# Last layer: the sums of the exponentials, one round of matmuls a unit, and a longer addition ahead of it

**Profile.** How to read it: one execution, slowest core, us unless ns; L and a number is a source line. 1 busy time by engine, 2 the same in 40 slices (tenths; PEclk the granted TensorE clock), 3 DMA queues, 4 the chain that set the end, 5 groups by cost and what they waited for, 6 DMA issues and landing times.

```text
span 2022.8 us, 32995 instructions
## 1 busy us (share of the span) xinstructions
PE 1672.9 (83%) x11132; PEld 947.7 (47%) x11132; DVE 1399.9 (69%) x2442; ACT 1034.4 (51%) x1531; POOL 714.4 (35%) x334
## 2 busy tenths in 40 slices
PE   5999899699999886676767776777577899999996
PEld 3666566456666542243434333343333344444443
DVE  3666665356565532899999999999622877777762
ACT  3566556356666622455555455555323655555541
POOL 3000050052434001476766766666502332222220
PEclk8999999789999987788788888787668999999997
DMA  3101041011121003101101011010000000000000
GB/s 101 47 32 43 33 127 47 16 55 70 46 80 41 16 0 85 31 1 36 30 8 36 4 32 36 4 32 21 1 0 1 30 16 16 15 15 15 0 0 5
DMA packets 20698, 62.10 MB, mean 31 GB/s; under 512 B 3397, under 2 KB 10614, under 8 KB 20600
## 3 DMA queue, kind: packets, MB, share of 16 engines
q1 hardware_dynamic: 17576, 53.50, 7.8%
q0 software_dynamic: 3024, 7.40, 1.4%
HBM read 48.38 MB, written 12.52 MB: 30 GB/s over the span
## 4 chain that ended last, share of the span: by engine, by line
PE 60%; issue 15%; DVE 15%; ACT 5%; POOL 2%; DMA 1%; DVEq 1%; SPq 0%; ACTq 0%; POOLq 0%
PE TR L801 8%; PE PS L924 8%; PE PS L785 7%; DVE m L2118 5%; PE PS L1108 4%; PE PO L819 4%; PE PM L951 4%; PE PO L951 4%; PE PS L753 3%; PE PS L1325 2%; DVE VV L2122 2%; DVE ACC L2122 2%; PE PS L748 2%; PE PM L1313 2%; PE PS L965 1%
## 5 line engine op out<-in xcount | busy, mean ns | idle before, releaser
L1108 PE MATMUL PS<-KTT,QP 128*128 128x500 f32 x336 | 240.2, 873 | 141.8 <-ACT ST L1633 127.1
L642 POOL TENSOR_SCALAR ST<-ST,limit 128x1500 f32<-128x1500 f32 x56 | 227.6, 4065 | 214.8 <-DVE limit L2182 214.8
L801 PE MATMUL TR<-ident,ST 112*125 112x112 f32 x1536 | 222.2, 281 | 1.5 <-issue 0.8
L801 PEld LDWEIGHTS TR<-ident,ST 112*125 112x125 f32 x1536 | 193.8, 191 | 60.8 <-issue 58.9
L1455 ACT ACTIVATE ST<-TR 125x448 f32<-125x448 f32 x256 | 138.6, 542 | 152.2 <-PE TR L801 152.2
L1108 PEld LDWEIGHTS PS<-KTT,QP 128*128 128x128 f32 x336 | 87.9, 277 | 261.3 <-issue 146.3
L2118 DVE MAX8 m<-VV 128x8 f32<-128x750 f32 x224 | 203.0, 927 | 0.0
L1446 ACT ACTIVATE ST<-ST,least_r 112x1500 f32<-112x1500 f32 x128 | 196.7, 1537 | 7.4 <-DVE least_r L1850 7.4
L646 POOL TENSOR_TENSOR ST<-ST 128x1500 f32<-128x1500 f32 x56 | 188.6, 3368 | 15.6 <-POOL ST L642 15.6
L1540 ACT ACTIVATE ST<-PS 125x448 f32<-125x448 f32 (+1 forms) x208 | 112.3, 542 | 156.8 <-PE PS L924 156.5
L524 POOL TENSOR_TENSOR QP<-ACC,hm 128x672 f32<-128x672 f32 x16 | 20.8, 1306 | 471.0 <-PE PS L785 360.1
(11 more groups left out here) (339 smaller groups left out, 3102.7 us busy)
## 6 DMA issues: line engine op xcount, KB each, us to landing
NAT<-in_ctx SPq DMA_DIRECT2D x20, 750.0 KB
CT<-ctx_transposed SPq DMA_DIRECT2D x12, 750.0 KB, 10.5
ctx_transposed<-CT SPq DMA_DIRECT2D x8, 750.0 KB, 3.3
ctx_normal<-NAT SPq DMA_DIRECT2D x8, 750.0 KB
NAT<-ctx_normal SPq DMA_DIRECT2D x8, 750.0 KB
big<-in_L_ffn_W POOLq DMA_DIRECT2D x2, 2048.0 KB, 13.2
ST<-in_ctx SPq DMA_DIRECT2D x4, 750.0 KB
ST<-ctx_transposed SPq DMA_DIRECT2D x4, 750.0 KB, 4.3
```

The source lines that it names most:

```text
L642: pool.tensor_scalar(P[:, k % 2, :], SC[:, k % 2, :], limit[:, k % 2:k % 2 + 1], None, ALU.is_ge).then_inc(S("reached"), 1)
L801: mm = pe.transpose(TR[0:CK, (k + r) % 2, m * PAIR:(m + 1) * PAIR], RP[0:PAIR, k % RING, c * CK:(c + 1) * CK], ident[0:PAIR, 0:PAIR])
L1108: mm = pe.matmul(PS[:, n, 0:500], QP[:, par, 128 * j:128 * j + 128], KTT[:, par, n * 500:(n + 1) * 500], start=True, stop=True)
```

**Old kernel.**

- time, median of 3 runs: 2024.72 us (2022.09 to 2024.9)
- the profiled execution's own time: 2024.52 us
- its span: 2022.8 us
- busy: PE, DVE, ACT, POOL: 1672.9, 1399.9, 1034.4, 714.4 us
- L965, 256 matmuls in all (PE): 14.9 us over EA + 14.9 us over SU
- L697, 16 additions (POOL): 65.8 us, mean 4111 ns
- L700, 16 additions (POOL): 28.0 us, mean 1750 ns
- L1985, 64 maxima (DVE): 88.7 us, mean 1385 ns

**Computes.**

```python
kv_input = jnp.concatenate([xn, latn], axis=1)      # 1500 + 56 rows
kv = kv_input @ Wkv
k, v = jnp.split(kv, 2, axis=-1)
weight = jnp.einsum('bhld,bhnd->bhln', q * scale, k * scale)
weight = jax.nn.softmax(weight, axis=-1)            # needs a sum over 1556 keys
out = jnp.einsum('bhln,bhnd->bhld', weight, v)
return out.reshape(b, l, INNER) @ Wo
```

**Change tried.** GpSimd adds chunks 8 to 11 into EA too, in an addition of its own that waits for the third group of exponentials. The latents are added after it. TensorE then sums EA alone.

```diff
                 pool.tensor_tensor(EA, SU[0:CK, up, 0:4, :], SU[0:CK, up, 4:8, :], ALU.add).then_inc(S("part_added3"), 1)
                 stand(pool, S("exp_made3"), 3 * u + 3)
-                stand(pool, S("part_added3"), u + 1)
+                stand(pool, S("part_added3"), 2 * u + 1)
+                pool.tensor_tensor(EA, EA, SU[0:CK, up, 8:12, :], ALU.add).then_inc(S("part_added3"), 1)
+                stand(pool, S("part_added3"), 2 * u + 2)
                 pool.tensor_tensor(EA[0:NQ, 0, :], EA[0:NQ, 0, :], SU[0:NQ, up, CH, :], ALU.add).then_inc(S("added3"), 1)
...
                     stand(pe, S("added3"), u + 1)
-                    for r in range(2):
-                        for m in range(4):
-                            e = EA[:, m, :] if r == 0 else SU[0:CK, up, 8 + m, :]
-                            mm = pe.matmul(PS[QUAD * m:QUAD * m + 1, 3, 0:UNIT], ones[0:CK, 0:1], e,
-                                           start=(r == 0), stop=(r == 1))
+                    for m in range(4):
+                        mm = pe.matmul(PS[QUAD * m:QUAD * m + 1, 3, 0:UNIT], ones[0:CK, 0:1], EA[:, m, :],
+                                       start=True, stop=True)
                     mm.then_inc(S("summed3"), 1)
```

**After the run.** Slower: a run takes 0.81% more time than it did.

The changed kernel takes 2039.83 us (median of 4 runs, 2039.34 to 2042.08) against 2024.28 us for the kernel before on the same chip: ratio 1.0081, 95% interval 1.0063 to 1.0098. It is 15.6 us slower. The profiled execution's span went from 2022.8 to 2038.0 us.

A forecast was written before the change was run, and what follows sets the result against it. The prediction took TensorE alone to set the pace where the change acts. It added about 10 us over 15 units and about 3 us at the last to 2024.7, near 2037 us, range 2018 to 2050.

The forecast's parts named there:

- A round of sums is worth 0.8 us a unit: TensorE's chain of waits: one of two rounds of sums goes, gaining 0.8 us a unit, 13 us over 16 units.
- Undisturbed, the second addition would be hidden: GpSimd: undisturbed, the new addition runs 1743.3 to 1747.3, the latents' to about 1749, ahead of the sums at 1751.78.
- The two engines shut each other out: GpSimd and VectorE: the new addition waits until 1744.0, runs to 1748.0; the second pair of maxima follows, to 1750.2.
- The latents' addition and the copy come among VectorE's last two operations: Unit's end: latents' 1.0 us and value copy's 1.46 us move VectorE's end from 1750.04 to between 1751.5 and 1754.
- 1.5 us lost a unit, 0.7 net, 10 us over 15 units: TensorE's turn of the maxima: 1.5 us lost against 0.8 gained a unit, 0.7 net, about +10 us over 15 units.
- The per-unit term: Each of 15 units: 1.5 us lost against 0.8 gained, 0.7 us net, about +10 us together.
- 3 us more at the end: Last unit's sums, already waiting for GpSimd: 4.0 us more with nothing to hide behind, less 0.8, about +3 us.
- the terms 10 and 3: Net loss over 15 units, about +10 us, and at the last unit's sums, about +3 us.
- The strongest way to faster: VectorE and GpSimd mostly miss each other or overlap freely, addition hidden: about 2016 us; faster by over 0.2% given 0.17.

**Why the prediction was right, and where its terms were off.**

The main cause is that GpSimd's additions and VectorE's maxima, both of which read two operands in SBUF, do not run at the same time. The new addition stands where the last maxima of a unit are due, so the 64 maxima took 131.0 us instead of 88.7, and TensorE, which needs them right after the sums, waited 13 times for 21.4 us in all where it had waited once for 3.1. With the same additions moved under VectorE's subtractions, which read one operand in PSUM, and the sums one part of the weighing later, the kernel took 2013.83 us instead of 2039.83. That the sums' place is not what counts is shown by an addition of 125 x 1500 whose result nobody reads, put into the kernel before: beside the maxima the kernel took 2033.97 us, with 8.4 us more in the 15 intervals between units, and the maxima 127.7 us; under the subtractions the kernel took 2025.01 us and the maxima 79.3 us. The profile before held the clue: the latents' addition took 1.71 us where its size called for 1.0, and a pair of maxima took 3.29 us behind a GpSimd copy instead of 2.22.

The Trainium skill, page "SBUF — State Buffer", section "Who interferes with whom", says that a VectorE instruction with two SBUF inputs contends with a GpSimd instruction that reads SBUF, that the port pair which the two share is an exclusive lock, and that a VectorE instruction with at most one SBUF input, outside the 2-port modes, does not contend. The traces agree: in one slot a maximum ended 0.96 us after the new addition, the latents' addition 0.98 us after that maximum, and subtractions with a PSUM operand took 3.95 us for two beside an addition of 3.37 us, as long as without one (3.95 us as well).

Point by point:

- A round of sums is worth 0.8 us a unit, 13 us over 16 units. Right for 15 of them: with the round taken out and no second addition in its place, the 15 intervals between units shrank by 11.1 us, 0.74 each. The last unit gave nothing back (see the end, below).
- Undisturbed, the second addition would be hidden. Right: moved out of the maxima's way, it costs nothing in the intervals (367.87 us with it, 367.91 without).
- The two engines shut each other out, and the addition waits for the pair of maxima in front of it and holds back the next. Right in kind and nearly in size: it ended 3.84 us after the pair before it, and of the next pair, the first maximum took 3.39 us. The whole pair took 6.96 us, where the prediction had it ready at 1745.43 and done at 1750.2, 4.8 us.
- The latents' addition and the copy come among VectorE's last two operations. Off by one place: they came earlier, between the two maxima of the pair, and the second took 3.55 us for it. VectorE then ran its last two operations undisturbed.
- 1.5 us lost a unit, 0.7 net, 10 us over 15 units. The 1.5 does not follow from the prediction's own times: VectorE done at 1754 at the latest against a turn due at 1752.6 is 1.4 us at most. The sum measured 11.5 us, but it came about otherwise, and that it is so near 10 is luck. In the last 12 intervals the net loss was only 4.0 us, 0.34 each, or 1.1 gross. One unit in four lost nothing and kept its 0.76 us: the one where TensorE projects the output, 3.49 us of work in front of the last scores; the chain of waits there is TensorE's alone. The first three intervals lost 7.5 us. In the first two of them GpSimd's two large additions ran one right behind the other across the maxima (four of which took 13.32 us against 9.74 in the second of these intervals), TensorE idled 2.51 and 2.67 us for them, and behind both waits its clock fell: 3.0 of the 7.5 us. The per-unit term was sized too high for the steady part, and the start of the layer was not looked at.
- 3 us more at the end. It measured 5.9. The additions came 4.1 us later, as priced. The 0.8 us of the removed round did not come back, because the one round took 1.61 us at the lower clock (granted 0.50), what two had taken. Slower matmuls behind it account for the rest: 0.8 us in those that spread the denominators (1.84 us instead of 1.02), 0.4 in the projection and 0.6 up to the end. The prediction put the clock at nothing. That the 6.91 us of waiting lowered it is not shown: with the round taken out and no second addition, TensorE waited 2.78 us at this place, as in the kernel before, and there too the one round took 1.61 us and the end grew by 1.7 us.

So 2037 us forecast and 2039.83 measured agree because the mechanism and the end were right in kind, and in part by luck: the terms 10 and 3 measured 11.5 and 5.9, and an earlier start of the layer of 2.1 us, in front of all that the change touches, took some of it back in the trace. The strongest way to faster, that the two engines overlap freely, did not occur at that place; 2016 us was its price, and 2013.83 is what the kernel takes once they no longer meet and the sums stand one part later.

**What to carry to other kernels.**

Work that moves from TensorE to an engine with idle time is free only if that engine may run at that moment. Before giving GpSimd more to do, list what VectorE does in the same stretch and how many operands it has in SBUF; the same change cost 15.6 us with its additions beside the maxima, and gained 10 us with them under the subtractions with a PSUM operand and the sums one part later. An operation that takes longer than its width calls for (1.75 us for 448 columns where 1792 take 4.0) already shows such a meeting in the profile of before.

**What was not expected of the hardware.**

With two maxima queued on VectorE, GpSimd's next operation still got in between them: the latents' addition started 0.78 us before the first maximum ended, ran, and was followed by two copies, so the second maximum took 3.55 us where it takes 1.1 alone.

A short wait costs twice when TensorE's clock falls behind it. After 2.51 us of waiting for the maxima, four matmuls took 2.77 us instead of 1.67. After 6.91 us of waiting a round of sums ended 1.61 us after its start where half of that is usual: the granted clock was 0.50 there, the lower of the two levels, 1.2 GHz against 2.4. But a wait did not always bring this. Behind 3.01 us ahead of the layer's first turn the four matmuls took 1.67 us. Behind 2.78 us ahead of the last sums two rounds took 1.61 us in the kernel before, and with one round taken out the one that was left took as long. What decides it is open.
